# A complex attention and interference layer: the first quarter's output projection is multiplied from split operands, imaginary parts first

## The chip, the cores and the metric

The kernel runs on one core of a Trainium2 chip. The metric is the device time of one execution in microseconds (us); smaller is better. Three executions of the kernel before took 717.35 to 718.35 us, median 718.28 us.

## The reference

Two encoders turn x (512 rows) into a real and an imaginary state of 4 tokens with 512 features. Eight-head attention follows, a projection with Wo, a mixing of tokens' features with int_Wr and int_Wi, and a superposition, a measurement and a layer norm. What the change touches is the step from attention output to projection:

```python
w = jax.nn.softmax(mag, axis=-1)
out_r = jnp.einsum('bhnm,bhmd->bhnd', w, vr).transpose(0, 2, 1, 3).reshape(Bsz, N, D)
out_i = jnp.einsum('bhnm,bhmd->bhnd', w, vi).transpose(0, 2, 1, 3).reshape(Bsz, N, D)
attn_r = out_r @ Wo_r.T + bo_r
attn_i = out_i @ Wo_i.T + bo_i
R = jnp.einsum('bnd,ned->bne', attn_r, int_Wr) - jnp.einsum('bnd,ned->bne', attn_i, int_Wi)
I = jnp.einsum('bnd,ned->bne', attn_r, int_Wi) + jnp.einsum('bnd,ned->bne', attn_i, int_Wr)
```

## The kernel before

Every engine walks the same hand-written list of steps, `front()` and then `back()`, and does its own share of each. Eight PSUM banks are handed out in rotation in that order: `begin(key)` makes TensorE wait until the tile that had the bank eight tiles earlier has been read out, `full(eng, key)` makes a reader wait for the tile, `read_of` waits for its evacuation.

The end of `front()` is: score 3, mix 0, turn 3, mix 1, turn_back 3, mix 2, mix 3. There are four head pairs c. A `mix` step multiplies values V with the attention weights of one pair: eight tiles in the order (h, gh, e), four quarters of the rows (2h+gh), each real (e=0, evacuated by ScalarE, L923) and imaginary (e=1, evacuated by VectorE, L1205). They land in MX[quarter], 512 columns for each pair and part. `turn` is the softmax of the last pair: a transpose on TensorE, then a chain of small instructions on VectorE (L1171 to L1187) and ScalarE (L909, L911). `turn_back` transposes the result back, VectorE copies it (L1191) and `spread(3)` writes two 2048-column tiles of weights (L1046), which mix 3 reads.

`back()` then runs over the four quarters bt. `attn` is the output projection: eight tiles (et, r) of 128 x 512, each summed over four chunks. Then come four `inter` tiles of three products each, whose weights SyncE loads into four places (L567), and on the other engines the superposition's elementwise work.

There are two kinds of product. In `products` (L585) both operands are split beforehand into a high part (fp32r, written by a ScalarE copy) and a low part (the difference, by a subtraction on VectorE or GpSimd), and three matmuls hi*hi, hi*lo, lo*hi replace one of float32. For quarters 1 to 3 the projection is done so; for quarter 0 it takes Wo and MX[0] as plain float32 (L749). Quarter 0's projection is followed by the step `wo`, in which ScalarE writes Wohi (L928) and VectorE Wolo (L1211) for the later quarters, and by `split` steps (L939, L1215, L1372) for the next quarter's values. Wo itself is loaded much earlier, at 309.8 us, into two ring slots, which Wolo overwrites in place. Wohi[0] lies on the ring region that the softmax uses, and Wohi[1] on the region that the last query/key product reads. MXhi lies where the attention weights of pair 2 are.

Of the kernel before, what the change touches and what calls it, by code (L numbers as in the profile page):

```python
# [41 lines left out]
P = 128  # L42
# [65 lines left out]
def back():  # L108
    steps = []
    for bt in range(BT):  # L110
        t = [("inter", bt, ec, np_) for ec, np_ in quarter(bt)]
        u = 2 * bt
        steps += [("attn", bt)]
        if bt:

            steps += [("supT", u - 2), ("cosines", u - 1), ("super", u - 1), ("moments", u - 1)]
        else:
            steps += [("wo",)]
        steps += [t[0]]
        if bt:  # L120
            steps += [("form", bt - 1, 0)]
        if bt < BT - 1:
            steps += [("split", bt + 1, 0)]
        steps += [t[1], ("n2", u)]
        if bt:
            steps += [("supT", u - 1)]
        steps += [("unit", u)]
        if bt < BT - 1:
            steps += [("split", bt + 1, 1)]
        if bt:  # L130
            steps += [("form", bt - 1, 1), ("norm", bt - 1)]
        steps += [t[2], ("cosines", u), t[3], ("n2", u + 1), ("super", u), ("moments", u), ("unit", u + 1)]
    last = BT - 1
    steps += [("meas", 0), ("evac", 0), ("cosines", u + 1), ("meas", 1), ("supT", u), ("evac", 1), ("square", 0), ("form", last, 0),
              ("super", u + 1), ("meas", 2), ("supT", u + 1), ("form", last, 1), ("amp", 0), ("evac", 2), ("square", 1), ("amp", 1),
              ("meas", last), ("square", 2), ("amp", 2), ("moments", u + 1), ("norm", last), ("evac", last), ("square", last)]
    steps += [("post", 0), ("pos", 0), ("amp", last), ("post", 1), ("pos", 1), ("norml", 0), ("out", 0), ("norml", 1), ("out", 1)]
    return steps + [("post", 2), ("pos", 2), ("norml", 2), ("post", 3), ("pos", 3), ("out", 2), ("norml", 3), ("out", 3)]


def tiles_of(step):
# [29 lines left out]
        return [(("mix", *a, h, gh, x), "mix_by_dve" if x else "mix_by_act", 1)  # L171
                for h in range(HALVES) for gh in range(2) for x in range(2)]
    if s == "attn":
        return [(("attn", *a, et, r), "ai_ready" if r else "ar_ready", 1) for et in range(KD) for r in range(2)]
    if s == "inter" or s == "meas":
        return [((s, *a, 0), "i_ready", 1), ((s, *a, 1), "r_ready", 1), ((s, *a, 2), "common_ready", 1)]
    if s == "supT":
# [36 lines left out]
def build(nc, out, vd, zd, dwd, md, xT, w1, w2r, w2i, wk, wq, wv, b2, wo, wint, mr, mi, wp, cols, rows, ident, mask, strength):  # L214
# [29 lines left out]
    with ExitStack() as ctx:  # L244
# [6 lines left out]
        def sem(name):  # L251
            if name not in sems:
                sems[name] = ctx.enter_context(nc.semaphore(name))
            return sems[name]
# [90 lines left out]
        def loaded(eng, ld):  # L345
            eng.wait_ge(sem(f"slot{load_at[ld] % SLOTS}"), 16 * (load_at[ld] // SLOTS + 1))

        def bank(key):
            return ps[number[key] % BANKS][:, :]
# [4 lines left out]
        def read_of(eng, key):  # L354
            s, n = emptied[number[key]]
            eng.wait_ge(sem(s), n)
# [219 lines left out]
        def _(pe):  # L576
            def begin(key):
                n = number[key]
                if n >= BANKS:
                    s, k = emptied[n - BANKS]  # L580
                    pe.wait_ge(sem(s), k)
# [14 lines left out]
            for st in steps:  # L596
# [134 lines left out]
                                mm.then_inc(sem("tile_full"), 1)  # L731
                if s == "attn":
                    (bt,) = a
                    if bt:
                        pe.wait_ge(sem("wo_lo_ready"), 2)
                        pe.wait_ge(sem("mx_lo_ready"), 2 * bt)
                    else:

                        for r in range(2):
                            loaded(pe, ("Wo", r))  # L740
                            read_of(pe, ("mix", C - 1, 0, 0, r))
                    for et in range(KD):
                        for r in range(2):
                            key = ("attn", bt, et, r)
                            begin(key)
                            for c in range(C):
                                if bt == 0:
                                    w = slot(("Wo", r)).rearrange("p (c f) -> p c f", c=C)
                                    mm = pe.matmul(bank(key), w[:, c, et * P:(et + 1) * P], MX[0][:, c, r, :], start=c == 0, stop=c == C - 1)  # L749
                                    continue  # L750
                                mm = products(bank(key), [z[r][:, c, et * P:(et + 1) * P] for z in (Wohi, Wolo)],
                                              [z[:, c, r, :] for z in (MXhi, MXlo[bt])], c == 0, c == C - 1)
                            mm.then_inc(sem("tile_full"), 1)
                if s == "inter":
                    bt, ec, np_ = a
                    for q in range(3):
# [48 lines left out]
        def _(act):  # L805
# [2 lines left out]

            act.activation(small[:, 60:61], two[:], ACT.Copy).then_inc(sem("act_begun"), 1)
            split_done = 0  # L810
            for st in steps:
                s, a = st[0], st[1:]
                while split_done < split_before(st):
# [98 lines left out]
                if s == "mix":  # L912
                    (c,) = a
                    if c == 0:
                        full(act, ("score", C - 1, GQ - 1, 1))

                        sums_out(act, 10)
                    for h in range(HALVES):
                        for gh in range(2):
                            key = ("mix", c, h, gh, 0)  # L920
                            full(act, key)
                            dst = MX[2 * h + gh][:, c, 0, :].rearrange("p (n g b) -> p g n b", n=N, g=4)
                            act.activation(dst, bank(key).rearrange("p (g n b) -> p g n b", g=4, n=N), ACT.Copy).then_inc(sem("mix_by_act"), 1)  # L923
                if s == "wo":

                    for r in range(2):
                        loaded(act, ("Wo", r))
                        act.activation(Wohi[r], slot(("Wo", r)).rearrange("p (c f) -> p c f", c=C), ACT.Copy).then_inc(sem("wo_hi_ready"), 1)  # L928
                if s == "split":
                    bt, j = a  # L930
                    if j == 0:
                        if bt > 1:
                            full(act, ("attn", bt - 1, KD - 1, 1))
                        for r in range(2):
                            read_of(act, ("mix", C - 1, bt // 2, bt % 2, r))
                        if bt == BT - 1:
                            act.wait_ge(sem("in_last"), 16)
                    cs = split_chunks(bt, j)
                    act.activation(MXhi[:, cs], MXf[bt][:, cs], ACT.Copy).then_inc(sem("mx_hi_ready"), 1)  # L939
                if s == "attn":  # L940
                    (bt,) = a
                    for et in range(KD):
                        for r in range(2):
                            key = ("attn", bt, et, r)
                            full(act, key)
                            act.activation(A[:, r, et, :], bank(key), ACT.Identity, bias=bias("boi" if r else "bor", et)).then_inc(sem("ai_ready" if r else "ar_ready"), 1)
                if s == "inter" or s == "evac":
                    key = (*st, 2) if s == "inter" else ("meas", *a, 2)
                    i = common_at[st]
# [58 lines left out]
        def _(dve):  # L1008
# [42 lines left out]
            for st in steps:  # L1051
# [143 lines left out]
                if s == "mix":  # L1195
# [4 lines left out]
                    for h in range(HALVES):  # L1200
                        for gh in range(2):
# [1 line left out]
                            full(dve, key)  # L1203
                            dst = MX[2 * h + gh][:, c, 1, :].rearrange("p (n g b) -> p g n b", n=N, g=4)
                            dve.tensor_copy(dst, bank(key).rearrange("p (g n b) -> p g n b", g=4, n=N)).then_inc(sem("mix_by_dve"), 1)  # L1205
                if s == "wo":

                    full(dve, ("attn", 0, KD - 1, 1))
                    for r in range(2):
                        dve.wait_ge(sem("wo_hi_ready"), r + 1)  # L1210
                        dve.tensor_tensor(Wolo[r], slot(("Wo", r)).rearrange("p (c f) -> p c f", c=C), Wohi[r], ALU.subtract).then_inc(sem("wo_lo_ready"), 1)  # L1211
                if s == "split" and a[0] == 1:
                    cs = split_chunks(*a)
                    dve.wait_ge(sem("mx_hi_ready"), a[1] + 1)
                    dve.tensor_tensor(MXlo[1][:, cs], MXf[1][:, cs], MXhi[:, cs], ALU.subtract).then_inc(sem("mx_lo_ready"), 1)  # L1215
                if s == "attn":
                    (bt,) = a
# [133 lines left out]
        def _(pool):  # L1351
# [4 lines left out]
            for st in steps:  # L1356
# [7 lines left out]
                if i is not None:  # L1364
                    pool.wait_ge(sem("hl_hi_ready"), i + 1)
                    pool.tensor_tensor(merged(i)[:, 1], merged_source(i), merged(i)[:, 0], ALU.subtract).then_inc(sem("hl_lo_ready"), 1)
                if s == "split" and a[0] > 1:

                    bt, j = a
                    cs = split_chunks(bt, j)  # L1370
                    pool.wait_ge(sem("mx_hi_ready"), 2 * bt + j - 1)
                    pool.tensor_tensor(MXlo[bt][:, cs], MXf[bt][:, cs], MXhi[:, cs], ALU.subtract).then_inc(sem("mx_lo_ready"), 1)  # L1372
                if s == "score":
                    (c,) = a
# [67 lines left out]
```

## Time and profile before

| what | value |
|---|---|
| median of three executions | 718.28 us |
| the profiled execution | 720.75 us, its span 719.0 us |
| TensorE matmul busy | 671.4 us, 93% of the span |
| VectorE, ScalarE, GpSimd busy | 443.6, 256.6, 151.7 us |
| mean granted TensorE clock | 0.981 of full speed |
| mix 1 | 343.4 to 352.2 us |
| mix 2 and mix 3 | 352.4 to 366.5 us |
| projection of quarter 0, float32 | 366.5 to 394.1 us |
| its four inter tiles | 394.1 to 437.0 us |
| projection of quarter 1, split | 437.1 to 458.9 us |

Times on the timeline are from the span's start. In a timeline row the columns are start, duration, engine, line, operation, output and inputs, count, and in brackets the idle time before it with what ended it; neighbouring instructions of one kind are merged.

### The profile page before, as it was taken

To read this page: it belongs to the slowest core of one execution; us is meant where nothing else is said; L and a number is where in the kernel's file an instruction comes from. 1 tells how busy PE (TensorE), PEld (TensorE's weight loads), DVE (VectorE), ACT (ScalarE), POOL (GpSimd) and SP (SyncE) were. 2 spreads that over 40 slices of the span, in tenths; PEclk is the share of its full clock that TensorE was granted. 3 is DMA by queue.
4 is the path that set the end of the run, shared out by engine and by line. 5 is a ranking of instruction groups with operands and counts; after the bars stand their busy time and mean duration, and the time that the engine had idled before them with its cause. 6 is when DMAs were issued, how large, how long until landed. Compare 5 with 4: busy or idle time off the path is not lost. (4 is left out here: it accounts for less than half of the span.)

```text
span 719.0 us, 10365 instructions
## 1 busy us (share of the span) xinstructions
PE 671.4 (93%) x4376; PEld 555.0 (77%) x4376; DVE 443.6 (62%) x609; ACT 256.6 (36%) x353; POOL 151.7 (21%) x97
## 2 busy tenths in 40 slices
PE   5989999999999999989999999999998999999693
PEld 4768887878888878868864878887887787899571
DVE  3743342553123466485810468988897989689877
ACT  3471020221234557443422353423542262322323
POOL 1531040213235765806000000023002300000000
PEclk9999999999999999999999999999999999999798
DMA  7365236571033069890151650393036305860001
GB/s 264 132 254 201 118 143 231 183 263 59 1 117 119 1 238 214 225 261 5 60 222 72 242 211 15 144 310 131 0 133 218 118 1 178 305 263 1 1 0 60
DMA packets 20559, 102.70 MB, mean 143 GB/s; under 512 B 2448, under 2 KB 2704, under 8 KB 13472
## 3 DMA queue, kind: packets, MB, share of 16 engines
q1 hardware_dynamic: 17184, 89.95, 36.9%
q10 hardware_dynamic: 3328, 12.08, 4.2%
q8 instruction: 35, 0.57, 0.3%
q14 instruction: 12, 0.10, 0.0%
HBM read 79.98 MB, written 22.04 MB: 142 GB/s over the span
## 5 line engine op out<-in xcount | busy, mean ns | idle before, releaser
L585 PE MATMUL bank<-R_split 128*128 128x512 f32 x1104 | 264.8, 394 | 6.7 <-issue 2.6
L585 PEld LDWEIGHTS bank<-R_split 128*128 128x128 f32 x1104 | 208.5, 190 | 53.5 <-issue 9.8
L769 PE MATMUL bank<-R 128*128 128x256 f32 x768 | 168.1, 380 | 6.8 <-issue 4.3
L769 PEld LDWEIGHTS bank<-R 128*128 128x128 f32 x768 | 145.0, 190 | 28.3 <-issue 9.1
L585 PE MATMUL bank<-R_split,ring_split 128*128 128x512 f32 x336 | 86.2, 392 | 0.0
L585 PEld LDWEIGHTS bank<-R_split,ring_split 128*128 128x128 f32 x336 | 62.9, 188 | 13.3 <-issue 0.2
L1361 POOL TENSOR_TENSOR R_split<-ring,R_split 128x1024 fp32r<-128x1024 f32 x17 | 43.5, 2583 | 123.4 <-ACT R_split L818 107.8
L1372 POOL TENSOR_TENSOR R_split<-R,R_split 128x2048 fp32r<-128x2048 f32 x4 | 21.1, 5274 | 203.8 <-ACT R_split L939 203.8
L1137 DVE COPY R<-bank 128x512 f32<-128x512 f32 x16 | 11.1, 692 | 62.0 <-PE bank L585 59.8
L791 PE MATMUL bank<-R,ring 128*128 128x128 f32 x384 | 46.1, 284 | 1.3 <-ACT R L984 0.8
L791 PEld LDWEIGHTS bank<-R,ring 128*128 128x128 f32 x384 | 45.7, 201 | 1.9 <-issue 1.1
L874 ACT ACTIVATE R<-bank 128x512 f32<-128x512 f32 x16 | 9.6, 598 | 79.2 <-PE bank L585 73.2
L1167 DVE TENSOR_REDUCE ring<-sq 128x16 f32<-128x256 f32 x32 | 13.4, 420 | 38.9 <-POOL sq L1383 38.9
L979 ACT ACTIVATE R<-R,stc 128x256 f32<-128x256 f32 x32 | 16.6, 590 | 57.9 <-DVE R L1273 57.9
L1108 DVE TENSOR_TENSOR R<-bank,R 128x512 f32<-128x512 f32 x32 | 22.1, 692 | 21.6 <-PE bank L585 21.4
L1154 DVE TENSOR_SCALAR R<-bank,zc 128x512 f32<-128x512 f32 x32 | 23.1, 747 | 19.9 <-PE bank L585 19.8
L697 PE MATMUL bank<-R 64*64 64x128 f32 x1024 | 29.2, 270 | 4.3 <-ACT R L896 3.6
L697 PEld LDWEIGHTS bank<-R 64*64 64x64 f32 x1024 | 28.2, 133 | 6.0 <-ACT R L896 5.1
L905 ACT ACTIVATE sq<-bank 128x512 f32<-128x512 f32 x32 | 18.7, 597 | 39.1 <-DVE ring L1167 24.6
L1380 POOL TENSOR_TENSOR sq<-sq 128x256 f32<-128x256 f32 x32 | 26.0, 811 | 26.8 <-ACT sq L905 26.8
L729 PE MATMUL bank<-R 128*64 128x128 f32 x512 | 30.7, 283 | 0.9 <-ACT sq L905 0.6
L1283 DVE SCALAR_TENSOR_TENSOR R<-R,stc 128x256 f32<-128x256 f32 x64 | 30.3, 545 | 1.9 <-ACT R L979 1.9
(134 smaller groups left out, 772.7 us busy)
## 6 DMA issues: line engine op xcount, KB each, us to landing
R<-weight_sums SPq DMA_DIRECT2D x23, 1024.0 KB, 4.8
R<-in_wint SPq DMA_DIRECT2D x21, 1024.0 KB, 6.8
weight_sums<-R SPq DMA_DIRECT2D x20, 512.0 KB, 3.2
values<-R ACTq DMA_DIRECT2D x16, 512.0 KB, 2.6
R<-values SPq DMA_DIRECT2D x8, 1024.0 KB, 16.0
ring<-in_w2r SPq DMA_DIRECT2D x2, 1024.0 KB, 6.6
ring<-in_wv SPq DMA_DIRECT2D x2, 1024.0 KB, 7.5
ring<-in_w2i SPq DMA_DIRECT2D x2, 1024.0 KB, 7.7
```

Of the source, the lines that this page charges most:

```text
L585: mm = pe.matmul(dst, lhs[x], rhs[y], start=start and n == 0, stop=stop and n == 2)
L697: mm = pe.matmul(bank(("score", c, gq, x))[j * N * TB:(j + 1) * N * TB, g * 2 * N * TB:(g + 1) * 2 * N * TB], KK[rows_, p_, at:at + N * TB ...
L729: mm = pe.matmul(bank(key)[64 * x:64 * x + 64, g * P:(g + 1) * P], V[:, gg, at:at + 64], PR[c][h][:, gh * 4 + g, x * N:(x + 1) * N, :], st ...
L769: mm = pe.matmul(bank(key)[:, n * EC:(n + 1) * EC], A[:, q, k, at:at + P], wp_[place][:, n, k, :], start=k == 0 and n == 0, stop=k == KD - ...
L791: mm = pe.matmul(bank(key)[:, o * P:(o + 1) * P], Ms[q][:, k, o * P:(o + 1) * P], rhs, start=k == 0 and o == 0, stop=k == KD - 1 and o == ...
L905: act.activation(sq[:, u % 2, :], bank(("score", c, gq, x)), ACT.Square).then_inc(sem("sq_ready"), 1)
L1108: dve.tensor_tensor(vst[i % STAGES][:, e * 512:(e + 1) * 512], bank(key), vb[:, e, n, :], ALU.add).then_inc(sem("v_ready"), 1)
L1154: dve.tensor_scalar(dst, bank(key).rearrange("p (s b) -> p s b", b=TB), zc[:, t, 1, c, n:n + 1], None, ALU.add).then_inc(sem("qk_by_dve"), 1)
L1283: mark(dve.scalar_tensor_tensor(W[:, j, :], cc[:, pair(i, j), :], strength_of(bt, i, j), W[:, j, :], ALU.mult, ALU.add), "sup_v")
L1361: pool.tensor_tensor(dst[:, 1], src, dst[:, 0], ALU.subtract).then_inc(sem("w_lo_ready"), 1)
L1372: pool.tensor_tensor(MXlo[bt][:, cs], MXf[bt][:, cs], MXhi[:, cs], ALU.subtract).then_inc(sem("mx_lo_ready"), 1)
L1380: pool.tensor_tensor(v[:, :, 0], v[:, :, 0], v[:, :, 1], ALU.add).then_inc(sem("masked"), 1)
```

## The change

The first quarter's projection goes through `products` as well, in the order r=1 for the four et and then r=0. The step `wo` is gone; its work and the split of quarter 0's values stand inside the mix steps:

- ScalarE: Wohi[1] after mix 0's evacuations; before mix 3's evacuations a wait for all attention weights (`prob_ready` 8), then Wohi[0], then MXhi of pairs 0 to 2 (128 x 3072); after mix 3's first evacuation MXhi of pair 3 (128 x 1024).
- VectorE: after mix 3's first imaginary tile the two low parts of MX[0] (128 x 3072 and 128 x 1024); the two Wolo are no longer its work.
- GpSimd: Wolo[1] at mix 1, Wolo[0] at mix 3, the latter after `mx_lo_ready` 2.
- TensorE: waits for `mx_lo_ready` 2 before the projection and for `wo_lo_ready` 1 and 2 ahead of its first imaginary and its first real tile.

```diff
-        else:
-            steps += [("wo",)]
+def projections(bt):
+    return [(et, r) for r in (1, 0) for et in range(KD)] if bt == 0 else [(et, r) for et in range(KD) for r in range(2)]
+
+def last_projection(bt):
+    return ("attn", bt, *projections(bt)[-1])
...
+                    pe.wait_ge(sem("mx_lo_ready"), 2 * (bt + 1))
+                    for et, r in projections(bt):
+                        if bt == 0 and et == 0:
+                            pe.wait_ge(sem("wo_lo_ready"), 2 - r)
+                        key = ("attn", bt, et, r)
+                        begin(key)
+                        for c in range(C):
+                            mm = products(bank(key), [z[r][:, c, et * P:(et + 1) * P] for z in (Wohi, Wolo)],
+                                          [z[:, c, r, :] for z in (MXhi, MXlo[bt])], c == 0, c == C - 1)
+                        mm.then_inc(sem("tile_full"), 1)
...
+            def upper_weights(r):
+                loaded(act, ("Wo", r))
+                act.activation(Wohi[r], slot(("Wo", r)).rearrange("p (c f) -> p c f", c=C), ACT.Copy).then_inc(sem("wo_hi_ready"), 1)
...
+                    if c == 3:
+                        act.wait_ge(sem("prob_ready"), 2 * C)
+                        upper_weights(0)
+                        for e in range(2):
+                            read_of(act, ("mix", 2, 0, 0, e))
+                        full(act, ("mix", 2, 1, 1, 1))
+                        act.activation(MXhi[:, 0:3], MXf[0][:, 0:3], ACT.Copy).then_inc(sem("mx_hi_ready"), 1)
...
+                            if (c, h, gh) == (3, 0, 0):
+                                for e in range(2):
+                                    read_of(act, ("mix", 3, 0, 0, e))
+                                act.activation(MXhi[:, 3:4], MXf[0][:, 3:4], ACT.Copy).then_inc(sem("mx_hi_ready"), 1)
+                    if c == 0:
+                        full(act, ("qk", C - 1, 1, N - 1, 1))
+                        upper_weights(1)
...
+                            if (c, h, gh) == (3, 0, 0):
+                                for j, cs in enumerate((slice(0, 3), slice(3, 4))):
+                                    dve.wait_ge(sem("mx_hi_ready"), j + 1)
+                                    dve.tensor_tensor(MXlo[0][:, cs], MXf[0][:, cs], MXhi[:, cs], ALU.subtract).then_inc(sem("mx_lo_ready"), 1)
...
+                if s == "mix" and a[0] in (1, 3):
+                    r = 1 - a[0] // 2
+                    pool.wait_ge(sem("wo_hi_ready"), 2 - r)
+                    if r == 0:
+                        pool.wait_ge(sem("mx_lo_ready"), 2)
+                    pool.tensor_tensor(Wolo[r], slot(("Wo", r)).rearrange("p (c f) -> p c f", c=C), Wohi[r], ALU.subtract).then_inc(sem("wo_lo_ready"), 1)
```

## Rows read from the trace of the kernel before

**Rows 1.** The page, busy time, share of the span, instructions

```profile
PE 671.4 (93%) x4376; PEld 555.0 (77%) x4376; DVE 443.6 (62%) x609; ACT 256.6 (36%) x353; POOL 151.7 (21%) x97
```

**Rows 2.** Timeline of TensorE's matmuls, 340 to 400 us

```profile
343.38 8.85 PE L729 MATMUL bank<-R 128*64 128x128 f32 x128 [0.30 <-DVE R L1205]
...
352.42 14.20 PE L729 MATMUL bank<-R 128*64 128x128 f32 x256
366.54 27.73 PE L749 MATMUL bank<-R,ring 128*128 128x512 f32 x64
394.11 6.21 PE L769 MATMUL bank<-R 128*128 128x256 f32 x28
```

**Rows 3.** Timeline, weight loads at both ends of quarter 1's split projection

```profile
437.05 2.72 PEld L585 LDWEIGHTS bank<-R_split,ring_split 128*128 128x128 f32 x12
...
458.85 0.59 PEld L779 LDWEIGHTS bank<-idn,R 128*128 128x128 f32 x4
```

**Rows 4.** Waits, 340 to 430 us: total, times, longest

```profile
DVE R L1223 <- ACT R L946: 26.5, 2, 14.0
```

**Rows 5.** Timeline of ScalarE, 340 to 400 us

```profile
340.24 2.06 ACT L923 ACTIVATE R<-bank 128x512 f32<-128x512 f32 x4
...
345.26 0.31 ACT L909 ACTIVATE ring<-ring 128x128 f32<-128x128 f32 x1 [1.66 <-DVE ring L1171]
...
358.80 0.60 ACT L923 ACTIVATE R<-bank 128x512 f32<-128x512 f32 x1 [1.15 <-PE bank L729]
...
396.70 1.90 ACT L928 ACTIVATE R_split<-ring 128x2048 fp32r<-128x2048 f32 x1
```

**Rows 6.** Timeline of VectorE, 340 to 367 us

```profile
342.55 2.48 DVE L1205 COPY R<-bank 128x512 f32<-128x512 f32 x4
...
345.67 0.29 DVE L1020 TENSOR_TENSOR ring<-ring 128x128 f32<-128x128 f32 x1 [0.45 <-ACT ring L909]
...
348.85 0.29 DVE L1187 TENSOR_TENSOR ring<-ring 128x128 f32<-128x128 f32 x1
...
352.88 0.28 DVE L1191 COPY ring<-bank 128x128 f32<-128x128 f32 x1
353.19 4.49 DVE L1046 TENSOR_TENSOR R<-ring,msk 128x2048 f32<-128x2048 f32 x2
```

**Rows 7.** Timeline of GpSimd, 244 to 250 us, during the first pair's softmax

```profile
245.04 4.63 POOL L1366 TENSOR_TENSOR R_split<-R,R_split 128x2048 fp32r<-128x2048 f32 x1 [1.16 <-ACT R_split L824]
```

**Rows 8.** Timeline of VectorE, 243 to 262 us

```profile
247.50 0.75 DVE L1154 TENSOR_SCALAR R<-bank,zc 128x512 f32<-128x512 f32 x1 [1.19 <-PE bank L585]
...
248.89 0.93 DVE L1020 TENSOR_TENSOR ring<-ring 128x128 f32<-128x128 f32 x1 [0.45 <-ACT ring L909]
```

**Rows 9.** Timeline, durations by size: VectorE and ScalarE

```profile
381.37 1.22 DVE L1223 TENSOR_TENSOR R<-R 128x1024 f32<-128x1024 f32 x1 [14.02 <-ACT R L946]
...
396.90 2.29 DVE L1211 TENSOR_TENSOR ring_split<-ring,ring_split 128x2048 fp32r<-128x2048 f32 x1 [0.57 <-ACT ring_split L928]
...
421.35 1.06 ACT L970 ACTIVATE R<-R 128x1024 f32<-128x1024 f32 x1
```

**Rows 10.** Windows: length, busy time (count) of PE, PEld, DVE, ACT, POOL, granted clock, DMA share, GB/s

```profile
309.80:312.60 2.80, 0.31 (x2) 0.30 (x2) 2.80 (x3) 0.52 (x1) 0.00 (x0) 1.00 1.02 209
312.60:316.10 3.50, 3.50 (x10) 2.72 (x9) 2.92 (x9) 1.59 (x2) 0.00 (x0) 0.51 1.02 207
...
343.30:346.70 3.40, 3.32 (x32) 3.35 (x34) 2.85 (x8) 1.73 (x3) 0.00 (x0) 0.51 0.23 93
...
428.80:430.20 1.40, 0.01 (x1) 0.00 (x0) 1.40 (x2) 0.00 (x0) 0.00 (x0) 1.00 1.01 427
430.20:437.00 6.80, 6.72 (x31) 5.98 (x32) 6.77 (x7) 0.00 (x0) 0.00 (x0) 1.00 0.27 112
...
674.30:684.60 10.30, 5.99 (x27) 5.65 (x28) 7.53 (x10) 2.73 (x5) 0.00 (x0) 0.51 0.00 0
```

**Rows 11.** Issues of SyncE, 340 to 480 us

```profile
367.86 1.20 SPq L567 DMA_DIRECT2D R<-weight_sums  x2
...
371.16 26.93 SPq L567 DMA_DIRECT2D R<-weight_sums  x2
```

**Rows 12.** DMA issues, 366 to 385 us: count, KB each, median us to landing

```profile
R<-weight_sums SPq DMA_DIRECT2D x3, 1024.0 KB, 8.4
```

More of the change, by code:

```diff
@@ L173, in tiles_of @@
     if s == "attn":
-        return [(("attn", *a, et, r), "ai_ready" if r else "ar_ready", 1) for et in range(KD) for r in range(2)]
+        return [(("attn", *a, et, r), "ai_ready" if r else "ar_ready", 1) for et, r in projections(*a)]
     if s == "inter" or s == "meas":
@@ L733, in _ @@
                     (bt,) = a
[L734 to L753, printed above, removed]
+                    pe.wait_ge(sem("mx_lo_ready"), 2 * (bt + 1))
[8 more added lines that the diff above has]
+                        mm.then_inc(sem("tile_full"), 1)
                 if s == "inter":
@@ L923, in _ @@
                             act.activation(dst, bank(key).rearrange("p (g n b) -> p g n b", g=4, n=N), ACT.Copy).then_inc(sem("mix_by_act"), 1)
[L924 to L928, printed above, removed]
+                            if (c, h, gh) == (3, 0, 0):
[5 more added lines that the diff above has]
+                        upper_weights(1)
                 if s == "split":
@@ L931, in _ @@
                     if j == 0:
-                        if bt > 1:
-                            full(act, ("attn", bt - 1, KD - 1, 1))
+                        full(act, last_projection(bt - 1))
                         for r in range(2):
@@ L941, in _ @@
                     (bt,) = a
[L942 to L946, printed above, removed]
+                    for et, r in projections(bt):
+                        key = ("attn", bt, et, r)
+                        full(act, key)
+                        act.activation(A[:, r, et, :], bank(key), ACT.Identity, bias=bias("boi" if r else "bor", et)).then_inc(sem("ai_ready" if r else "ar_ready"), 1)
                 if s == "inter" or s == "evac":
@@ L1205, in _ @@
                             dve.tensor_copy(dst, bank(key).rearrange("p (g n b) -> p g n b", g=4, n=N)).then_inc(sem("mix_by_dve"), 1)
[L1206 to L1211, printed above, removed]
+                            if (c, h, gh) == (3, 0, 0):
+                                for j, cs in enumerate((slice(0, 3), slice(3, 4))):
+                                    dve.wait_ge(sem("mx_hi_ready"), j + 1)
+                                    dve.tensor_tensor(MXlo[0][:, cs], MXf[0][:, cs], MXhi[:, cs], ALU.subtract).then_inc(sem("mx_lo_ready"), 1)
                 if s == "split" and a[0] == 1:
                     cs = split_chunks(*a)
-                    dve.wait_ge(sem("mx_hi_ready"), a[1] + 1)
+                    dve.wait_ge(sem("mx_hi_ready"), a[1] + 3)
                     dve.tensor_tensor(MXlo[1][:, cs], MXf[1][:, cs], MXhi[:, cs], ALU.subtract).then_inc(sem("mx_lo_ready"), 1)
@@ L1370, in _ @@
                     cs = split_chunks(bt, j)
-                    pool.wait_ge(sem("mx_hi_ready"), 2 * bt + j - 1)
+                    pool.wait_ge(sem("mx_hi_ready"), 2 * bt + j + 1)
                     pool.tensor_tensor(MXlo[bt][:, cs], MXf[bt][:, cs], MXhi[:, cs], ALU.subtract).then_inc(sem("mx_lo_ready"), 1)
```

## The prediction

> **What bounds the kernel now.** I read the page first, then the timeline of the end of the mixing and of the projection engine by engine, then the waits and the windows with the granted clock. TensorE is busy for 93% of the span [rows 1]; the reader is to see that around the change it has no gap at all: mix 2 and 3, quarter 0's projection and the first inter tiles follow one another at 352.42, 366.54 and 394.11 [rows 2]. So only TensorE's own time, and any gap that the change puts into it, moves the end. VectorE and ScalarE have room: in the projection VectorE waits 14.0 us at once for ScalarE's evacuations [rows 4].
>
> **What TensorE saves.** The float32 projection lasts from 366.54 to 394.11, 27.6 us [rows 2]. Quarter 1's, already split and of the same shape, has its 96 weight loads from 437.05 to 458.85, 21.8 us [rows 3]. Quarter 0 will have the same 96 matmuls: 27.6 - 21.8 = 5.8 us saved.
>
> **What leaves the end of the projection.** Wohi and Wolo, 2 x 1.90 on ScalarE [rows 5] and 2 x 2.29 on VectorE [rows 9], lay behind the projection, under the inter tiles, while TensorE ran on: nothing is gained there. What counts is when the same work ends at its new place.
>
> **Wo[1], during mix 0 and 1.** ScalarE's four evacuations of mix 0 end at 342.30 [rows 5]; Wohi[1] then takes 1.90 to 344.2. That alone moves the softmax's first ScalarE step, at 345.26 [rows 5], by at most 0.2 us, as its table load comes behind the copy. GpSimd then subtracts Wolo[1]. The nearest row is the same shape, 4.63 us [rows 7], so from 344.2 to 348.8, over the softmax chain of VectorE. The first pair shows what that does: with GpSimd at work from 245.04 to 249.67, a VectorE instruction that reads PSUM kept its 0.75 us, but the small L1020, with two SBUF inputs, took 0.93 us, from 248.89 to 249.82 [rows 8], where it took 0.29 in the last pair [rows 6]. It ended 0.15 us after GpSimd. So now L1020 ends at 349.0, not 345.96, and the chain, whose last step L1187 ended at 349.14 [rows 6], ends at 352.15, 3.0 us later. TensorE reaches turn_back at 352.2 and waits nothing to speak of there. But VectorE's first evacuation of mix 1 stands behind the chain, and mix 2's first tile needs that bank: 352.1 + 0.69 + 0.14 for the hand-over (342.55 to 343.38 has the same two, [rows 2, 6]) is 352.9, against 352.42. Price: 0.5 us, and mix 3 ends at 367.0. If VectorE were not held, this would be zero; if GpSimd started after L1020, GpSimd would wait instead; bounds 0 and, with a subtraction a microsecond longer, 1.5.
>
> The Trainium skill, SBUF — State Buffer, section "SBUF: two separate sides", calls the port pair that VectorE and GpSimd share an exclusive lock, whoever starts first keeping it for the whole instruction, and counts VectorE instructions with two SBUF inputs among those that need it. The trace agrees: 0.93 us against 0.29, ending 0.15 us after GpSimd [rows 6, 7, 8]. By that rule the time is the sum below; had GpSimd run beside VectorE, it would be 0.5 us less.
>
> **Wo[0] and the values, during mix 3.** VectorE's queue after the chain: four evacuations of mix 1 (2.48 us, [rows 6]) to 354.5, L1191, then spread(3) from 354.8, 4.49 us [rows 6], to 359.3. ScalarE's last evacuation of mix 2 was 358.80 to 359.40 [rows 5], now 0.5 later, 359.9. So the later of the two for ScalarE's new wait is its own queue, and the chain runs:
> - Wohi[0]: 359.8 + 1.90 = 361.7.
> - MXhi of three pairs, 3072 columns. No row has this size; from 1.06 us for 1024 and 1.90 for 2048 [rows 5, 9] it is 2.74 us: 364.3.
> - VectorE's low part of the same: from 1.22 and 2.29 us [rows 9] 3.36 us: 367.7. ScalarE meanwhile evacuates one tile and splits pair 3 (0.6 + 1.06 + waits, by 366.1), covered by VectorE.
> - Low part of pair 3, 1.22 us with 0.1 overlap: 368.8. Hand-over 0.15: TensorE starts at 369.0.
>
> Behind ScalarE's new work stand mix 3's other evacuations, behind VectorE's the three imaginary ones, which end near 371. Who waits: the projection's tiles 2 and 3, needed at 374 and 377 (2.7 us a tile), and SyncE. Its four weight loads were issued from 367.86 and 371.16 and landed in 8.4 us [rows 11, 12]; 3.4 us later, after 371.2 and 374.6, they are in by 383, and the inter tiles begin after 390. That cover is 7 us; without it every microsecond late would be one on the end. GpSimd's Wolo[0], 369.0 to 373.7, is needed at the fifth tile, 369.0 + 4 x 2.7 = 379.9. It reads SBUF while VectorE only evacuates PSUM, so it holds nobody. The last real tile is evacuated just before the inter tile needs it: its fourth chunk comes 2.6 us after the projection ends (12 of the matmuls at 0.22 us, [rows 2]), and the evacuation takes 0.7; hidden.
>
> **Sum.** TensorE starts the projection 369.0 - 366.5 = 2.5 us later and is 5.8 us quicker: -3.3 us. All that follows is triggered by TensorE and moves with it. In the profiled execution 720.75 would become 717.5 (span 715.7); this execution lies 2.5 us above the median of three, and from the median it is 718.28 - 3.3 = 715.0 us. Bounds of the start: 368.5 (VectorE not held by GpSimd, the 3072 columns as estimated) and 370.0 (GpSimd 1.2 us longer, and 0.3 for hand-overs), that is 714.5 to 716.0.
>
> **The clock.** TensorE will stand idle for 2.0 us, from 367.0 to 369.0, which it never did here. After an idle stretch of 2.5 us near 310 it ran at half the clock (0.51, that is 1.2 GHz instead of 2.4) for 3.4 us; after patchy work just before 343.4 the same. After 1.4 us without a matmul at 428.8 the clock stayed full [rows 10]. Two microseconds lie between. If it falls, mix 1 gives the price: 8.85 us with 3.4 us at half clock, where mix 2 and 3 take 7.1 us each [rows 2, 10], so 1.7 us. I take no fall as slightly likelier, since the gap is preceded and followed by dense work, unlike the one at 343.
>
> The Trainium skill, TensorE: Matmul & The Clock Gate, Part 1, says that the half rate is the default and only recent activity releases it, which speaks against a change that makes TensorE wait and makes it cheap to do so only when short. By that rule alone the result would be 716.7, by the row at 428.8 it would be 715.0.
>
> **Rivals.**
> 1. The clock falls once in the new gap: -3.3 + 1.7 = -1.6, 716.7 us. For: the row at 310 [rows 10]. Against: the row at 428.8. Chance 0.33.
> 2. The split chain ends later than I count, by the softmax being held longer or by the 3072-column instructions: a start at 371 to 372 and with the longer gap also a fall: -3.3 + 2 + 1.7 = +0.4, about 718.3 (717.6 to 718.9), no measurable change. For: five waits in a row, each of which I give at most 0.15. Against: every duration but one has a row. Chance 0.13.
> 3. Slower: after its pause of 6.3 us late in the kernel TensorE stayed at half clock for 10.3 us [rows 10]. If the pause before the projection is answered so, 5.1 us are lost: -3.3 + 5.1 = +1.8, 720.1 us. It decides from a half-clock stretch of 6.6 us on. Against: the work after that pause was itself patchy (6.0 of 10.3 us busy), the projection is dense. Chance 0.04.
> 4. The change doesn't delay TensorE as much: GpSimd's subtraction doesn't hold the chain and ScalarE comes earlier, start at 368.0 or before: 714.0. Chance 0.05.
>
> **How the numbers follow.** The forecast, 715.0 (own range 714.4 to 716.0), has 0.45; rivals 1 to 4 have 0.33, 0.13, 0.04 and 0.05. The range reaches from 714.2 to 717.7: it leaves out the upper part of rival 2, rival 3 and the lower part of rival 4. 0.2% of 718.28 is 1.44 us, about what a measurement of this kernel can tell from no change. Faster by more, below 716.8: forecast, rival 4 and half of rival 1, 0.67. Within 0.2%: the other half of rival 1 and rival 2, 0.28. Slower: rival 3 and a little of rival 2, 0.05.
>
> **What the profile of the changed kernel would show.** L1020 of the last pair at 3 us or so, ending at about 349.0, beside a GpSimd subtraction from 344.2; mix 2's first matmul at 352.9; ScalarE's 3072-column copy of 2.7 us from 361.6 and VectorE's of 3.4 us from 364.4; TensorE idle from 367.0 to 369.0, waiting for VectorE's subtraction; the projection 21.8 us long and the first inter matmul at 390.8. A granted clock of 0.5 just behind 369 and a projection of 23.5 us would be rival 1. I am wrong if the projection starts after 370, if TensorE waits at the fifth tile for Wolo[0], or if the inter tiles wait for weights that SyncE issued late.

## The result and the profile after

Over 20 executions of each kernel the changed one took 717.46 us (median; 715.48 to 719.72), the one before 720.11 us (716.6 to 721.73): a ratio of 0.997, 95% interval 0.9956 to 0.9984, that is 2.2 us faster (1.2 to 3.2); the two medians themselves are 2.65 us apart. The three times shown ahead of the prediction were in the lower third of what that kernel does. The profiled execution took 717.88 us with a span of 716.0 us, 3.0 us less than before.

TensorE's busy time fell by 5.4 us against [rows 1], VectorE's and ScalarE's rose by 2.8 and 2.9 us, GpSimd's by 9.6 us for two instructions more. The page's busy line:

```profile
PE 666.0 (93%) x4408; PEld 560.7 (78%) x4408; DVE 446.4 (62%) x609; ACT 259.5 (36%) x355; POOL 161.3 (23%) x99
```

TensorE's matmuls from mix 1 to the first inter tile, from the timeline (L736 answers to L729, L592 to L585, L766 to L769):

```profile
343.25 7.21 PE L736 MATMUL bank<-R 128*64 128x128 f32 x128 [0.30 <-DVE R L1217]
352.02 0.30 PE L720 MATMUL bank<-idn,ring 128*128 128x128 f32 x1 [1.56 <-DVE ring L1199]
352.62 15.86 PE L736 MATMUL bank<-R 128*64 128x128 f32 x256 [0.30 <-DVE R L1217]
370.28 0.73 PE L592 MATMUL bank<-R_split 128*128 128x512 f32 x2 [1.80 <-DVE R_split L1221]
...
392.20 8.15 PE L766 MATMUL bank<-R 128*128 128x256 f32 x37
```

Beside [rows 2] one sees three things. The projection lasts 21.9 us instead of 27.6. In front of it TensorE waits 1.80 us for VectorE's subtraction. And it waits 1.56 us at turn_back for the end of the softmax, where it waited for nothing before, since mix 1 took only 7.21 us here and not 8.85. What holds the softmax is in GpSimd's timeline, and VectorE's beside it (answers to [rows 6, 7, 8]):

```profile
344.03 4.53 POOL L1384 TENSOR_TENSOR ring_split<-ring,R_split 128x2048 fp32r<-128x2048 f32 x1 [1.98 <-ACT R_split L812]
370.37 4.61 POOL L1384 TENSOR_TENSOR ring_split<-ring,ring_split 128x2048 fp32r<-128x2048 f32 x1 [21.81 <-DVE R_split L1221]
```

```profile
344.81 0.28 DVE L1183 TENSOR_SCALAR ring<-bank 128x128 f32<-128x128 f32 x1
345.68 3.03 DVE L1032 TENSOR_TENSOR ring<-ring 128x128 f32<-128x128 f32 x1 [0.59 <-ACT ring L912]
...
351.58 0.29 DVE L1199 TENSOR_TENSOR ring<-ring 128x128 f32<-128x128 f32 x1
351.79 2.48 DVE L1217 COPY R<-bank 128x512 f32<-128x512 f32 x4
...
354.49 4.49 DVE L1058 TENSOR_TENSOR R<-ring,msk 128x2048 f32<-128x2048 f32 x2
...
365.73 4.50 DVE L1221 TENSOR_TENSOR R_split<-R,R_split 128x3072 fp32r<-128x3072 f32 x2 [1.77 <-ACT R_split L928]
```

The instruction with two SBUF inputs takes 3.03 us and ends 0.15 us after GpSimd (348.56), as it did in the first pair. ScalarE's part of the chain, from its timeline (answers to [rows 5]):

```profile
360.65 0.60 ACT L934 ACTIVATE R<-bank 128x512 f32<-128x512 f32 x1 [1.15 <-PE bank L736]
361.15 1.90 ACT L812 ACTIVATE ring_split<-ring 128x2048 fp32r<-128x2048 f32 x1
362.95 2.75 ACT L928 ACTIVATE R_split<-R 128x3072 fp32r<-128x3072 f32 x1
365.60 0.59 ACT L934 ACTIVATE R<-bank 128x512 f32<-128x512 f32 x1
366.22 1.06 ACT L938 ACTIVATE R_split<-R 128x1024 fp32r<-128x1024 f32 x1
```

The windows (columns as in [rows 10]) tell of the clock:

```profile
350.40:352.60 2.20, 0.36 (x3) 0.15 (x2) 1.76 (x6) 2.15 (x5) 0.00 (x0) 1.00 0.00 0
352.60:356.80 4.20, 4.18 (x46) 4.20 (x48) 4.17 (x6) 0.70 (x2) 0.00 (x0) 0.59 0.32 129
368.50:370.30 1.80, 0.02 (x1) 0.02 (x1) 1.80 (x3) 0.23 (x1) 0.00 (x0) 1.00 0.00 0
370.30:374.00 3.70, 3.70 (x16) 3.06 (x17) 1.72 (x3) 0.64 (x1) 3.63 (x1) 1.00 0.32 121
```

The half-clock stretch, which lay in mix 1 before, lies in mix 2 now, just behind the new wait at turn_back: mix 2 and 3 took 15.86 us, not the 14.20 of [rows 2]. Behind the gap of 1.8 us the clock stayed full. SyncE's four weight loads, from 372.53 on, landed in 8.1 us (the median of three) and 9.3 us, and TensorE waits neither for them nor for Wolo[0] at the fifth tile:

```profile
372.53 1.20 SPq L574 DMA_DIRECT2D R<-weight_sums  x2
```

```profile
R<-weight_sums SPq DMA_DIRECT2D x3, 1024.0 KB, 8.1
R<-in_wint SPq DMA_DIRECT2D x1, 1024.0 KB, 9.3
```

### The profile page after: what moved, and what is told of

Its sections match the earlier page's. It is cut to its first block and busy times, and to the rows that moved or that the text cites. A ratio compares the mean times of both kernels' runs of the same rounds, so it can differ in the third digit from the quotient of the medians.

```text
span 716.0 us, 10437 instructions
## 1 busy us (share of the span) xinstructions
PE 666.0 (93%) x4408; PEld 560.7 (78%) x4408; DVE 446.4 (62%) x609; ACT 259.5 (36%) x355; POOL 161.3 (23%) x99
## 5 line engine op out<-in xcount | busy, mean ns | idle before, releaser
L592 PE MATMUL bank<-R_split 128*128 128x512 f32 x1136 | 274.5, 394 | 7.5 <-DVE R L1166 2.9
L592 PEld LDWEIGHTS bank<-R_split 128*128 128x128 f32 x1136 | 214.3, 190 | 55.5 <-issue 8.8
L766 PE MATMUL bank<-R 128*128 128x256 f32 x768 | 168.1, 380 | 6.8 <-issue 4.1
L766 PEld LDWEIGHTS bank<-R 128*128 128x128 f32 x768 | 145.0, 190 | 27.9 <-issue 8.6
L592 PE MATMUL bank<-R_split,ring_split 128*128 128x512 f32 x400 | 103.3, 392 | 0.0
L592 PEld LDWEIGHTS bank<-R_split,ring_split 128*128 128x128 f32 x400 | 74.9, 188 | 15.8 <-issue 0.2
L1371 POOL TENSOR_TENSOR R_split<-ring,R_split 128x1024 fp32r<-128x1024 f32 x17 | 43.5, 2582 | 123.2 <-ACT R_split L821 107.7
L1044 DVE TENSOR_TENSOR R<-R 128x1024 f32<-128x1024 f32 x20 | 30.9, 1584 | 1.7 <-DMA weight_sums<-R 1.7
L736 PE MATMUL bank<-R 128*64 128x128 f32 x512 | 30.7, 283 | 1.2 <-ACT sq L908 0.6
```

The source lines that it names most:

```text
L592: mm = pe.matmul(dst, lhs[x], rhs[y], start=start and n == 0, stop=stop and n == 2)
L736: mm = pe.matmul(bank(key)[64 * x:64 * x + 64, g * P:(g + 1) * P], V[:, gg, at:at + 64], PR[c][h][:, gh * 4 + g, x * N:(x + 1) * N, :], st ...
L766: mm = pe.matmul(bank(key)[:, n * EC:(n + 1) * EC], A[:, q, k, at:at + P], wp_[place][:, n, k, :], start=k == 0 and n == 0, stop=k == KD - ...
L1044: dve.tensor_tensor(dwt[at][k], second, first, op).then_inc(sem("sum_ready"), 1)
L1371: pool.tensor_tensor(dst[:, 1], src, dst[:, 0], ALU.subtract).then_inc(sem("w_lo_ready"), 1)
```

## The experiments

All ratios are to the kernel before, run beside them. The most telling distance in each profile is from mix 1's first matmul to mix 2's first, and to the first inter matmul: TensorE's own instructions and their order up to mix 1 are the same in all of them. Whole spans are a poorer measure, since mix 1 starts anywhere from 342.09 to 345.75 us in the thirteen profiles.

**The changed kernel once more.**

> The changed kernel itself, once more, to see which of its gaps belong to it. If the two waits are its own (VectorE's softmax chain held by GpSimd, 3.0 us on one instruction; TensorE idle about 2 us before the projection), both are there again and the projection starts 7.9 to 8.1 us after VectorE's last mixing-weight tile; ratio to before 0.996 to 0.998. The stretch of half clock may lie elsewhere: in mix 1 (then no wait at turn_back) or in mix 2 (then about 1.6 us of wait). If instead the place of the half-clock stretch is fixed by the change, it lies in mix 2 again.

Median 717.94 us, ratio 0.9986 (0.9972 to 1.0). Its timeline of TensorE:

```profile
344.09 8.71 PE L736 MATMUL bank<-R 128*64 128x128 f32 x128 [0.30 <-DVE R L1217]
353.48 14.19 PE L736 MATMUL bank<-R 128*64 128x128 f32 x256 [0.30 <-DVE R L1217]
369.48 0.73 PE L592 MATMUL bank<-R_split 128*128 128x512 f32 x2 [1.81 <-DVE R_split L1221]
391.38 28.87 PE L766 MATMUL bank<-R 128*128 128x256 f32 x133
```

With mix 1 partly at half clock, as in the profile of before, the distances are as forecast: mix 2 starts 9.39 us after mix 1 (forecast 9.5, before 9.04), the projection 25.4 (25.6), the inter tiles 47.3 (47.4) instead of 50.7. The held softmax and the gap before the projection are the change's own. The place of the half-clock stretch is not, and with it the wait at turn_back is gone, since TensorE now arrives as late as the softmax does.

**GpSimd's Wolo[1] after the softmax.**

```diff
                     pool.wait_ge(sem("wo_hi_ready"), 2 - r)
+                    if r == 1:
+                        pool.wait_ge(sem("prob_ready"), 2 * C)
```

> GpSimd's subtraction of Wolo[1] waits until all attention weights are written, so nothing holds the last softmax. Theory (the hold costs time): the held instruction falls from 3.0 to 0.3 us, TensorE waits no more at turn_back, mix 3 ends 0.5 to 3 us earlier, the gap of 2 us before the projection stays; 0.5 to 3 us faster than the changed kernel, ratio to before about 0.995. Rival (only the split chain on ScalarE and VectorE counts, the hold lies beside it): same time as the changed kernel within 0.3 us, with the wait moved to the front of the projection.

Median 714.92 us, ratio 0.994 (0.9916 to 0.9964). From its timeline, first the instruction that had been held:

```profile
345.83 0.29 DVE L1032 TENSOR_TENSOR ring<-ring 128x128 f32<-128x128 f32 x1 [0.60 <-ACT ring L912]
```

```profile
343.38 7.21 PE L736 MATMUL bank<-R 128*64 128x128 f32 x128 [0.29 <-DVE R L1217]
350.78 14.20 PE L736 MATMUL bank<-R 128*64 128x128 f32 x256
366.80 0.73 PE L592 MATMUL bank<-R_split 128*128 128x512 f32 x2 [1.82 <-DVE R_split L1221]
390.32 29.95 PE L766 MATMUL bank<-R 128*128 128x256 f32 x138
```

Mix 2 starts 7.40 us after mix 1, 2 us earlier than in the changed kernel; the gap of 1.8 us is unchanged. So the hold costs 2 us where mix 1 is at full clock. ScalarE's copy Wohi[1] is still where the change put it and costs TensorE nothing there. In the medians the move is worth 3.0 us against the changed kernel (717.94 in the same round, 6 and 12 executions); what lies beyond the 2 us is not shown. In this execution the clock fell in the projection, 1.6 us after the gap, which made it 23.5 us long:

```profile
364.80:366.80 2.00, 0.18 (x5) 0.01 (x1) 2.00 (x3) 0.45 (x1) 0.00 (x0) 1.00 0.00 0
366.80:368.40 1.60, 1.60 (x6) 1.30 (x7) 1.60 (x3) 0.00 (x0) 1.51 (x1) 0.92 0.00 0
368.40:371.70 3.30, 3.30 (x9) 2.58 (x8) 0.14 (x1) 0.49 (x1) 3.06 (x1) 0.52 0.62 201
```

This is the first rival, with its price of 1.7 us, at its place, though in another kernel.

**ScalarE's Wohi[0] after the values.**

```diff
-                        act.wait_ge(sem("prob_ready"), 2 * C)
-                        upper_weights(0)
...
                                 act.activation(MXhi[:, 3:4], MXf[0][:, 3:4], ACT.Copy).then_inc(sem("mx_hi_ready"), 1)
+                                act.wait_ge(sem("prob_ready"), 2 * C)
+                                upper_weights(0)
```

> ScalarE writes Wohi[0] after the two MXhi instead of before them. Theory (the wait before the projection is the chain Wohi[0], MXhi, MXlo): MXhi starts 1.9 us earlier, TensorE's gap of 1.8 us before the projection shrinks to 0 to 0.3, the fifth tile doesn't wait for Wolo[0]; 1.5 to 2 us faster than the changed kernel, ratio about 0.995. Rival (VectorE's own queue sets the start): the gap stays above 1 us and the time is the same.

Median 715.77 us, ratio 0.9939 (0.9917 to 0.9962). The gap shrank from 1.81 to 0.47 us, and Wolo[0] was still done in time:

```profile
368.16 0.73 PE L592 MATMUL bank<-R_split 128*128 128x512 f32 x2 [0.47 <-DVE R_split L1221]
390.06 30.16 PE L766 MATMUL bank<-R 128*128 128x256 f32 x139
```

TensorE gained 1.3 us in the timeline, not 1.9, since ScalarE now waited 0.4 us for mix 2's last tile before MXhi, whose place holds that pair's attention weights. The medians are 2.2 us apart (717.94 and 715.77); the rest of that is within the spread.

**Both moves.**

> Both moves together. If the two costs are separate they add: no wait at turn_back, none before the projection, mix 1 to 3 as before, the projection 21.8 us: 5.5 to 5.8 us faster than before, ratio 0.992. If the clock is what matters, the fewer gaps also leave at least one half-clock stretch (1.7 us) fewer in the mixing than the changed kernel has. If the rival of the two runs above holds, no better than either of them.

Median 714.6 us, ratio 0.993 (0.9907 to 0.9953). From mix 1 to the inter tiles 44.1 us: no wait at turn_back, 0.55 us before the projection.

```profile
344.04 7.21 PE L736 MATMUL bank<-R 128*64 128x128 f32 x128 [0.30 <-DVE R L1217]
351.43 14.19 PE L736 MATMUL bank<-R 128*64 128x128 f32 x256
366.18 0.74 PE L592 MATMUL bank<-R_split 128*128 128x512 f32 x2 [0.55 <-DVE R_split L1221]
388.12 32.10 PE L766 MATMUL bank<-R 128*128 128x256 f32 x148
```

In the timeline the two costs are separate and add: 2.0 and 1.3 us, together 3.2 (47.3 to 44.1). The medians can't show that: against the changed kernel the moves gave 3.0, 2.2 and together 3.3 us, from 6, 7 and 4 executions.

**No new waits at all.** This is the kernel before, whose first projection reads memory that is split already, but holds old query and key weights. It leaves out the projection's own operands, Wo and the values, so its output is not the layer's and only its time counts:

```diff
-                                    w = slot(("Wo", r)).rearrange("p (c f) -> p c f", c=C)
-                                    mm = pe.matmul(bank(key), w[:, c, et * P:(et + 1) * P], MX[0][:, c, r, :], start=c == 0, stop=c == C - 1)
+                                    w = R2s[:, 0:2048].rearrange("p (c f) -> p c f", c=C)
+                                    v = R2s[:, 2048:4096].rearrange("p (c q) -> p c q", c=C)
+                                    mm = products(bank(key), [w[:, c, et * P:(et + 1) * P]] * 2, [v[:, c, :]] * 2, c == 0, c == C - 1)
```

> The kernel before, its first projection as 96 fp32r matmuls on data that is split already (old query/key weights, not Wo and the values: the projection's operands are left out), no new wait and no moved work. The bound of what the change can give. Theory (TensorE saves 27.6 - 21.8 and the rest of the kernel follows it): 5.8 us less, ratio 0.992, no gap before or behind the projection. Rival (something later takes part of it back): the inter tiles wait for weights or for VectorE's work, and less than 5 us is left.

Median 714.21 us, ratio 0.9922 (0.9901 to 0.9943), 5.6 us less. From mix 1 to the inter tiles 43.4 us (345.54 to 388.96) against 49.1 in those executions of the kernel before whose mix 1 was at full clock, 5.7 us. The term of the sum for TensorE is right, and nothing later takes it back in these times.

**A finer wait on top of both moves.**

```diff
-                    pe.wait_ge(sem("mx_lo_ready"), 2 * (bt + 1))
+                    pe.wait_ge(sem("mx_lo_ready"), 2 * bt + (2 if bt else 1))
...
                         for c in range(C):
+                            if (bt, et, r, c) == (0, 0, 1, C - 1):
+                                pe.wait_ge(sem("mx_lo_ready"), 2)
```

> Both moves of the run before, and TensorE waits only for the low part of pairs 0 to 2 before the projection and for pair 3's before the last chunk of the first tile. VectorE's last 1.1 us lie beside TensorE's first nine matmuls: the gap of 0.55 us before the projection goes; 0.5 us less than with both moves, ratio 0.992. If the gap stays, the larger subtraction is what TensorE waits for.

Median 712.76 us, ratio 0.9911 (0.9889 to 0.9933), the fastest kernel of the study. Its timeline has no gap from mix 1 to the inter tiles, 43.5 us, as without splits:

```profile
349.79 14.20 PE L736 MATMUL bank<-R 128*64 128x128 f32 x256
363.92 0.74 PE L592 MATMUL bank<-R_split 128*128 128x512 f32 x2
...
385.85 34.48 PE L768 MATMUL bank<-R 128*128 128x256 f32 x159
```

**Imaginary and real tiles in turn.**

```diff
-    return [(et, r) for r in (1, 0) for et in range(KD)] if bt == 0 else [(et, r) for et in range(KD) for r in range(2)]
+    return [(et, r) for et in range(KD) for r in (1, 0)] if bt == 0 else [(et, r) for et in range(KD) for r in range(2)]
```

> The changed kernel with the first projection's tiles alternating imaginary and real. The second tile then needs Wolo[0], which GpSimd ends 4.8 us after the projection's start, while one tile takes 2.7 us: TensorE waits 2.1 us at the second tile; 2 us slower than the changed kernel, ratio to before about 1.0, and perhaps a half-clock stretch on top. Rival (the order is of no use, as GpSimd's work is done in time): same as the changed kernel.

Median 719.53 us, ratio 0.9999 (0.9985 to 1.0012). The wait is where it was expected, 1.69 us and not 2.1:

```profile
374.13 3.02 PE L592 MATMUL bank<-R_split,ring_split 128*128 128x512 f32 x12 [1.69 <-POOL ring_split L1384]
```

From mix 1 (344.05) to the inter tiles (393.31) it is 49.3 us, 2.0 more than in the changed kernel's second profile and no less than the 49.1 of the kernel before at full clock. Without "imaginary parts first" the change gives nothing that the times show.

**The kernel before, twice more.**

> The kernel before once more, for the place of its half-clock stretches. Theory (the clock falls at other places in other executions, also with unchanged code): mix 1 is at full clock in some, then mix 3 ends 1.7 us earlier than in the first profile with no wait at turn_back, and the span is shorter by as much. Rival (the place is fixed): half clock from 343.3 to 346.7 again.

> A third profile of the kernel before. Mix 1 takes 7.2 us at full clock or 8.8 with a half-clock stretch; from mix 1's first matmul to the first inter matmul 49.1 or 50.7 us. The latter is expected in the smaller part of the executions (3 of the 10 profiled so far fell there).

718.55 and 721.49 us. In both, mix 1 was at full clock, and mix 2 followed at once:

```profile
342.15 7.21 PE L729 MATMUL bank<-R 128*64 128x128 f32 x128 [0.29 <-DVE R L1205]
349.55 14.19 PE L729 MATMUL bank<-R 128*64 128x128 f32 x256
363.68 27.73 PE L749 MATMUL bank<-R,ring 128*128 128x512 f32 x64
```

So 7.40 us from mix 1 to mix 2, and 49.1 to the inter tiles. The first profile, on which the prediction rests, shows the rarer case: of the thirteen executions profiled in all, mix 1 was slowed in three.

**The hold alone.** The kernel before, to which only this was added, plus two waits far behind it, in the step `wo`:

```diff
+                    if c == 0:
+                        full(act, ("qk", C - 1, 1, N - 1, 1))
+                        loaded(act, ("Wo", 1))
+                        act.activation(Wohi[1], slot(("Wo", 1)).rearrange("p (c f) -> p c f", c=C), ACT.Copy).then_inc(sem("extra_hi"), 1)
...
+                if s == "mix" and a[0] == 1:
+                    pool.wait_ge(sem("extra_hi"), 1)
+                    pool.tensor_tensor(R2s[:, 2048:4096].rearrange("p (c f) -> p c f", c=C), slot(("Wo", 1)).rearrange("p (c f) -> p c f", c=C), Wohi[1], ALU.subtract).then_inc(sem("extra_lo"), 1)
```

> The kernel before with only the split of Wo[1] added during mix 0 and 1 (ScalarE copy, GpSimd subtraction into unused memory, its result used by nobody; the first projection stays float32). Theory (the held softmax costs TensorE's time by itself): L1020 of the last pair takes 3.0 us; mix 2 starts 9.4 us after mix 1, against 7.4 us in an execution whose mix 1 is at full clock and 9.0 us where it is not; 0.3 to 2 us slower than before, ratio 1.001 to 1.003. Rival (the hold lies beside other work): the same 3.0 us on VectorE, but mix 2 no later, ratio 1.000.

Median 721.8 us, ratio 1.0034 (1.0018 to 1.0051): 2.4 us slower (1.3 to 3.7), where 0.3 to 2 were expected; the forecast upper end lies inside the interval.

```profile
346.16 3.03 DVE L1024 TENSOR_TENSOR ring<-ring 128x128 f32<-128x128 f32 x1 [0.59 <-ACT ring L909]
```

```profile
343.73 7.21 PE L729 MATMUL bank<-R 128*64 128x128 f32 x128 [0.29 <-DVE R L1209]
352.50 0.30 PE L713 MATMUL bank<-idn,ring 128*128 128x128 f32 x1 [1.57 <-DVE ring L1191]
353.10 14.20 PE L729 MATMUL bank<-R 128*64 128x128 f32 x256 [0.30 <-DVE R L1209]
```

Mix 2 starts 9.37 us after mix 1, and the inter tiles (394.80) 51.1 us after it instead of 49.1.

**The changed kernel, a third profile.**

> A third profile of the changed kernel. From mix 1's first matmul to the first inter matmul 47.3 us whether mix 1 is at full clock or not, as the held softmax fills the difference, and 49.0 if a half-clock stretch falls in mix 2 or in the projection.

716.66 us. Mix 1 at full clock, the half-clock stretch in mix 2, 49.0 us from mix 1 (342.09) to the inter tiles (391.07):

```profile
351.47 15.86 PE L736 MATMUL bank<-R 128*64 128x128 f32 x256 [0.30 <-DVE R L1217]
```

## Why the prediction was wrong

The direction was right, the forecast of 715.0 us was too good. The kernel gained 2.2 us (1.2 to 3.2; 2.65 between the medians), and not 3.3; and the level from which the 3.3 was subtracted, 718.28, was that of three short executions out of a spread of 716.6 to 721.7. The median of twenty is 1.8 us higher. So 717.46 lies 2.5 us above the forecast: 1.8 for the level, 0.65 for the smaller gain between the medians. Against 718.28 it is only 0.8 us less. That 717.46 is still inside the stated 714.2 to 717.7 says little, since that range hangs on the same low level.

- **TensorE saves 5.8 us: right.** 21.9 us instead of 27.6; 5.6 us faster when nothing else changes.
- **The old splits were off the path: right.** From the first inter matmul to the end of the span it is 324.5 to 325.4 us in the three profiles of the kernel before and 323.8 to 324.7 in the three of the changed one: nothing behind the projection got longer.
- **The hold on the softmax: the mechanism right, the size wrong.** This is the step that failed: "TensorE reaches turn_back at 352.2 and waits nothing to speak of there", priced at 0.5 us. The hold and mix 2's start were forecast to about 0.1 us (9.5 us after mix 1, measured 9.37 to 9.39), but they were compared with the wrong state of the kernel before: I took TensorE's arrival from one profile, in which mix 1 had a half-clock stretch. That stretch was 1.6 us of slack. In the other two profiles of the kernel before it is absent. Whatever the clock does in mix 1, mix 2 now starts 9.37 to 9.39 us after it, in all six profiles with the hold; without the hold it starts after 7.40 in six profiles (7.39 in one of them), or 9.04 in one. So the hold costs 0.35 us in the rarer case and 2.0 in the usual one. The bounds that I gave, 0 and 1.5, missed it. Added alone it made the kernel 2.4 us slower; taken out of the changed kernel it brought mix 2's start 2.0 us closer. The second profile of the changed kernel meets the forecast step by step because it fell into the same rarer case as the first profile of before; in the usual case the forecast gain would have been 1.5 us smaller.
- **The clock: rival 1 is part of the result, at another place.** I looked for the fall behind the gap before the projection. It came, in two of three profiles of the changed kernel, behind the wait at turn_back, where mix 2 and 3 took 15.86 us instead of 14.2. A wait of 1.56 or 1.57 us at turn_back stands in four profiles, and the fall behind it came in two of them; in the nine profiles without such a wait it never came there. That the wait causes it is possible, but not shown beyond this count. Behind the gap of 1.8 us it came once in the five profiles that have that gap.
- **The chain Wohi[0], MXhi, MXlo: right.** 1.90, 2.75 and 4.50 us together for both subtractions, gap 1.80 against a forecast of 2.0.
- **GpSimd's Wolo[0], SyncE's loads and the last real tile's evacuation hidden: right.** There was no wait at any of them; the alternating order shows that the first is hidden only through "imaginary parts first".
- **Rivals 2, 3 and 4 did not come, but one of the signs of being wrong did.** The projection of the profiled execution started at 370.28, after the 370 that was named, and the inter tiles at 392.20 and not 390.8. The chain that rival 2 doubted was on time. What came late was the end of mix 3, behind the slower mix 2: against mix 1 the projection starts after 27.0 us in the two profiles with that fall, and after 25.4 in the one without, where 25.6 was forecast.

The Trainium skill, SBUF — State Buffer, "Who interferes with whom", says that a VectorE instruction with two SBUF inputs contends with a GpSimd instruction that reads SBUF, and that one with at most one SBUF input, outside VectorE's two-port modes, does not. The runs agree: 3.03 us for the one, and an unchanged 0.28 us for L1183, which reads PSUM, during the same subtraction. The kernel before had it as

```profile
344.95 0.28 DVE L1171 TENSOR_SCALAR ring<-bank 128x128 f32<-128x128 f32 x1
```

Put together from the profiles: mix 1 to inter takes 50.7, 49.1 and 49.1 us before (mean 49.6), 49.0, 47.3 and 49.0 after (mean 48.4). That is 1.2 us of mean gain with three on each side, at the edge of the interval measured with twenty (1.2 to 3.2); the run beside the second profile, 0.9986, gave 1.0 us (0 to 2.0). How often each combination occurs is not known better than that.

## What to carry to other kernels

A queue that one profile shows as just in time may be so because the engine that arrives was slow in that execution; before a hold is costed at nothing, take the arrival of the waiting engine at full speed too. Work moved to a nominally free engine is free only if it holds up no instruction of a chain that others wait for: here one wait, which made GpSimd run it 12 us later, gave TensorE 2 us back where mix 1 was at full clock. And when a split feeds a matmul, order the feeding engine by the consumer's first need (values first, the second half of the weights last) and let the consumer wait by chunk: with all three the stretch from mix 1 to the inter tiles is 43.5 us, as without any splits, and the change gives all of the 5.7 us.

## What the runs showed of the hardware

Where the clock is halved differs between executions of the same code: mix 1 was slowed by 1.5 to 1.7 us in three of thirteen profiles though all have the same pauses of TensorE before it. The pause of 1.56 us at turn_back was followed by a half-clock stretch in two of four profiles, the one of 1.8 us before the projection in one of five. A VectorE instruction with two SBUF inputs (0.29 us by itself) took 3.03 us beside a GpSimd subtraction and ended 0.15 us after it.
